# Cross attention: order of the first read-out of attended values on ScalarE and VectorE

**Profiler page.** One profiled execution on the slowest core, in us unless ns is written; L12 is line 12 of the kernel. 1 busy time (PEld: TensorE's weight loads), 2 busy tenths in 40 slices (PEclk: granted clock), 3 DMA queues, 4 the chain that ended last, 5 costly groups with the idle time before them and its releaser, 6 DMA issues.

```text
span 846.8 us, 14116 instructions
## 1 busy us (share of the span) xinstructions
PE 731.3 (86%) x5022; PEld 587.9 (69%) x5024; DVE 659.7 (78%) x1032; ACT 359.0 (42%) x950; POOL 460.5 (54%) x422
## 2 busy tenths in 40 slices
PE   5669897779689998998999899899989999999583
PEld 5558786567567786786778677687868777786461
DVE  6897889887796786869578686958777696968887
ACT  4577787643442433333233433424342442334322
POOL 4864557755573466347355735735472464445235
PEclk9999999899899999999999999999989999999886
DMA  8000000013211011000201110120102010000002
GB/s 305 2 1 1 2 1 26 19 57 112 88 51 75 1 50 50 24 10 40 74 0 50 33 41 3 46 74 0 50 0 74 0 50 12 0 25 1 1 6 94
DMA packets 9518, 32.80 MB, mean 39 GB/s; under 512 B 1296, under 2 KB 1424, under 8 KB 7056
## 3 DMA queue, kind: packets, MB, share of 16 engines
q1 hardware_dynamic: 9104, 31.37, 10.7%
q0 software_dynamic: 384, 1.05, 0.4%
HBM read 30.32 MB, written 2.10 MB: 38 GB/s over the span
## 4 chain that ended last, share of the span: by engine, by line
PE 43%; DVE 37%; issue 13%; ACT 5%; POOL 1%; DVEq 0%; DMA 0%; ACTq 0%; POOLq 0%
PE bank L337 10%; PE bank L339 9%; PE bank L338 9%; DVE rot_sb L1272 6%; PE bank L535 5%; DVE rope_s_sb L1265 4%; DVE rope_s_sb L1264 4%; DVE o2l_sb L1289 2%; DVE vdl_sb L1279 2%; ACT pT2h_sb L673 2%; DVE s_sb L1392 2%; PE both L564 1%; DVE pT2l_sb L1405 1%; PE bank L454 1%; DVE pT1l_sb L1345 1%
## 5 line engine op out<-in xcount | busy, mean ns | idle before, releaser
L337 PE MATMUL bank<-woh_sb,o2h_sb 128*128 128x512 f32 x256 | 109.9, 429 | 36.2 <-DVE o2l_sb L1289 36.2
L337 PE MATMUL bank<-xTh_sb,wqh_sb 128*128 128x512 f32 (+1 forms) x320 | 122.5, 383 | 1.0 <-DVE rope_s_sb L1265 0.7
L339 PE MATMUL bank<-xTh_sb,wql_sb 128*128 128x512 f32 (+1 forms) x320 | 119.4, 373 | 0.0
L338 PE MATMUL bank<-xTl_sb,wqh_sb 128*128 128x512 f32 (+1 forms) x320 | 119.1, 372 | 0.0
L339 PE MATMUL bank<-woh_sb,o2l_sb 128*128 128x512 f32 x256 | 104.7, 409 | 0.0
L338 PE MATMUL bank<-wol_sb,o2h_sb 128*128 128x512 f32 x256 | 104.6, 409 | 0.0
L673 ACT ACTIVATE q2h_sb<-rot_sb 128x512 bf16<-128x512 f32 x64 | 40.4, 631 | 145.6 <-DVE rot_sb L1272 145.6
L1295 DVE TENSOR_TENSOR x_sb<-x_sb,bank 128x512 f32<-128x512 f32 x64 | 43.9, 686 | 72.0 <-PE bank L339 72.0
L1272 DVE TENSOR_TENSOR rot_sb<-rot_sb,rope_s_sb 128x512 f32<-128x512 f32 x80 | 87.5, 1094 | 2.8
L337 PEld LDWEIGHTS bank<-woh_sb,o2h_sb 128*128 128x128 f32 x256 | 49.9, 195 | 55.9 <-issue 27.6
L1086 POOL TENSOR_TENSOR s_sb<-s_sb,rs_sb 128x512 f32<-128x512 f32 x30 | 30.7, 1043 | 101.4 <-DVE rs_sb L1401 101.4
(11 more groups left out here) (214 smaller groups left out, 2259.7 us busy)
## 6 DMA issues: line engine op xcount, KB each, us to landing
wq_raw_sb<-wq SPq DMA_DIRECT2D x9, 1024.0 KB, 6.8
wo_raw_sb<-wo SPq DMA_DIRECT2D x8, 1024.0 KB, 4.8
wv_raw_sb<-wv SPq DMA_DIRECT2D x9, 256.0 KB, 2.7
wk_raw_sb<-wk SPq DMA_DIRECT2D x9, 256.0 KB, 2.9
x_sb<-x SPq DMA_DIRECT2D x8, 256.0 KB, 7.4
wq_raw_sb<-ctxT SPq DMA_DIRECT2D x2, 1024.0 KB, 6.4
out<-x_sb SPq DMA_DIRECT2D x8, 256.0 KB, 2.0
s_sb<-mask SPq DMA_DIRECT2D x4, 128.0 KB, 5.4
```

The lines of the kernel that those rows point to most:

```text
L337: nc.tensor.matmul(o, lhs[0], rhs[0], start=first, stop=False)
L338: nc.tensor.matmul(o, lhs[0], rhs[1], start=False, stop=False)
L339: return nc.tensor.matmul(o, lhs[1], rhs[0], start=False, stop=last)
```

**Starting point.**

- median of three runs: 852.03 us
- profiled execution, its own time: 848.6 us
- its span: 846.8 us
- TensorE matmul busy: 731.3 us (86%)
- VectorE busy: 659.7 us (78%)
- GpSimd busy: 460.5 us (54%)
- ScalarE busy: 359.0 us (42%)
- TensorE before the out projection (L337), idle until `o2l_sb` (L1289): 36.2 us
- L1272, sum of a rotation, x80: 87.5 us, mean 1094 ns
- L1289, low part of attended values, x32: 1205/1224/1225 ns (min/median/max)

**Computes.**

```python
x = x + _L0_attn_ref(_layernorm(x), L0_attn_Wq, L0_attn_Wk, L0_attn_Wv, L0_attn_Wo)
x = x + _L0_xattn_ref(_layernorm(x), ctx_4096, ctx_4096, pos_BxS2, mask_BxSxS2_ik0, ...)
x = x + _L0_ffn_ref(_layernorm(x), qweight_t, wscale, bias)

def _L0_xattn_ref(query, key, value, position_ids, src_mask, Wq, Wk, Wv, Wo):
    # query, key, value [16, 64, 512]; 32 query heads, 8 key/value heads of 128
    q, k, v = heads(query @ Wq), heads(key @ Wk), heads(value @ Wv)
    q = q * cos + _rotate_half(q) * sin
    k = k * cos + _rotate_half(k) * sin
    scores = jnp.einsum('bhqd,bhkd->bhqk', q, repeat(k)) / jnp.sqrt(128.)
    attn = jax.nn.softmax(jnp.where(mask == 0, -1e9, scores), axis=-1)
    x = jnp.einsum('bhqk,bhkd->bhqd', attn, repeat(v))
    return heads_joined(x) @ Wo
```

**Change tried.** On ScalarE, `out_hi2(i - 1, 0)` moves from behind the middle part of query 1 and the two weight pieces to a place ahead of `query(2)`, the high part of the third rotation. On VectorE, `lo(0)` moves from behind `turn(3)` to a place ahead of it, right behind the sum of the third rotation (`combine(a2, i, hf, 2)`). TensorE, GpSimd and the sync engine keep their lists, and no instruction is added or taken away.

```diff
@@ ScalarE, step2 @@
                 if not first:
                     probs_hi(i - 1, 0)
                     probs_hi(i - 1, 1)
+                    out_hi2(i - 1, 0)
                 query(2)
                 middle(i, hf, 1)
                 next_piece(2)
                 next_piece(3)
-                if not first:
-                    out_hi2(i - 1, 0)
                 query(3)
                 middle(i, hf, 2)
                 query(4)
@@ VectorE, step2 @@
                     probs_lo(i - 1, 0)
                     probs_lo(i - 1, 1)
                 combine(a2, i, hf, 2)
+                lo(0)
                 turn(3)
-                lo(0)
                 turn(4)
                 add(0)
                 lo(1)
```

**Predicted.** The prediction took the loop between VectorE and TensorE as the bound, with the second low part later by 0.85 or 0.8 us a step: about 12 us over 14 steps, giving 863 us, range 853 to 869.

**Outcome.** Change in run time: +1.8%.

The kernel after takes 869.24 us (median of four runs, 863.81 to 871.81) against 853.32 us: a ratio of 1.0182, interval 1.012 to 1.0244. It is slower, as forecast. The 869.24 us lie at the upper edge of the predicted 853 to 869 us and 6 us above the most likely value; taken as the ratio, on the 852.03 us that the kernel before was first given as, they are 867.5 us. The change costs 15.9 us where the forecast had 11. The traces of the kernel after come from its slowest execution, 871.81 us.

A forecast was written before the change was run, and what follows sets the result against it.

The forecast's parts named there:

- the path: The loop of a cross step: VectorE's low parts release TensorE's out projections, after which TensorE's scores release VectorE again.
- first hand-over: First low part, VectorE to TensorE: ready about two microseconds earlier, so TensorE's 1.58 us idle before it goes.
- the second had only 0.5 us in hand: Second low part, VectorE to TensorE: some 1.35 us later against about 0.5 us in hand, so 0.85 us more per step.
- the saved wait: TensorE's saved 1.58 us before the first out projection was to return as a longer wait before the third.
- VectorE's idle time: VectorE, before the first low part: about 1.35 us idle awaiting the high part, with both rotations later.
- GpSimd's subtractions: VectorE's fourth sum escapes them, 0.8 us less; the last sum, 0.69 us before, meets two and loses about as much.
- the steps with `hf` 1: There VectorE's wait is shorter, about 0.8 us, but GpSimd is busier with weight pieces: 0.8 us more per step taken.
- the price of lateness: Cost of the later second low part: 0.85 us or 0.8 us per step, about 12 us over 14 steps.
- the rivals: Strongest: last sum avoids GpSimd too, about 849 us; chance faster by over 0.5% 0.06, within 0.5% 0.14.

**Why the prediction was right in direction, and where its sum was off.**

**The main cause.** The kernel got slower, 869.24 us against 853.32, and the larger part of that, about 9 of 16 us, is TensorE's clock, which fell more often; the rest is that the second read-out of attended values comes later in each step. The change took out one wait of TensorE, before the first out projection of a step, and put another in its place, before the third; behind that one the granted clock then fell in each of the 14 steps of the loop (traced execution). With ten extra matmuls in the new wait, and everything else as in the kernel after, the time was 850.24 us in place of 869.24, and the clock stayed at 1.00 over the loop: 19.0 us by the clock. The rest is the second low part of the attended values, which comes later: with the waits filled in both kernels the new order took 850.24 us and the old 843.27, so 7.0 us. The kernel before itself loses about 853.3 - 843.3 = 10 us to the clock (12 us if its 855.49 us from beside that measurement are taken). So of the 16 us that the change costs about 7 are lateness, and about 9 are that the kernel after loses more to the clock (19 us) than the kernel before (10 us). These are differences of medians, and the kernel before alone spreads over 8 us, so the 9 may be off by two or three, down to an even split.

**Right: the path.** The prediction said that the first hand-over from VectorE to TensorE gets shorter, that the second had only 0.5 us in hand, and that the saved wait returns before the third out projection. TensorE's wait of 1.58 us before the first projection (in steps with `hf` 0, those in which no weights are split) is gone, and one of 2.44 us stands before the third; in steps with `hf` 1 it is 3.1 us before the third in place of 2.88 us before the first.

**Right: VectorE's idle time is what makes the second low part late.** 1.35 us of idle time in front of the first low part were worked out for the step with `hf` 0, 1.42 us measured. With the move made on VectorE alone, without the earlier read-out on ScalarE, this idle time was 2.13 and 3.17 us, and two steps took 78.4 us at full clock in place of 74.7. With the three products of the fourth rotation put into that idle time two steps took 74.8 us and the kernel 844.57 us, against 850.24 us for the kernel after with only its wait filled. The move on ScalarE alone took 850.38 us, so it does no harm.

**Right for one step in two: GpSimd.** The prediction let the fourth sum of a rotation on VectorE escape GpSimd's subtractions and the last one meet them. In steps with `hf` 0 both happened (0.69 and 1.38 us). The Trainium skill, GPSIMD Engine Reference, section Specifications, says that GpSimd's interface to SBUF is shared with VectorE, with contention for VectorE instructions that have two SBUF inputs. The traces agree: the sums of `rot_sb` and `rope_s_sb` take 0.69 us alone and mostly 1.3 to 1.9 beside GpSimd, while the products with an operand in PSUM stay at 0.66 to 0.70.

**Missed in size: the steps with `hf` 1.** About 0.8 us of idle time in front of the first low part, and 0.8 us more per step, were taken; 0.20 us of idle time were measured. The attended values were there earlier than estimated: the last of their matmuls began at 466.82 in the kernel before, a good microsecond before VectorE's third sum was done (468.00). And in such steps the last sum had often met GpSimd already in the old order (1.84 us in the step around 400 us); in the new one it takes 1.39 us. From the end of the third sum to the second low part it is 10.55 us now, against 10.87 in that step before and about 10.0 in one where the last sum had run alone. By these spacings the lateness comes mainly from the steps with `hf` 0, where it was 9.96 us and is now 11.11. In all the price of lateness was put at 0.8 to 0.85 us a step, some 12 us. Measured with full clock it is 7.0 us over the kernel: from the second low part of the first loop step to that of the last step, 14 steps on, the filled kernels take 526.9 us (255.51 to 782.36) in the new order and 519.8 us (256.01 to 775.76) in the old, which is 0.5 us a step.

**Missed: the clock.** "TensorE's saved 1.58 us returns as a longer wait before the third out projection" treated the wait as time alone. Neither the sum nor the rivals had a term for what stands behind it: after TensorE had been idle the granted clock of the third projection was 0.64, and it took 4.6 us (453.49 to 458.08) in place of 3.0 (441.75 to 444.73). Two steps take 78.4 us in the kernel after and 75.4 us with the wait filled, so 1.5 us a step.

**The number.** That the most likely value is only 6 us off is in part luck. The price of lateness had been put 5 us too high, and the clock, 9 us net, was not in the sum at all; the two misses offset each other in part (12 - 5 + 9 = 16 us). The kernel before was also measured 1.3 us slower (853.32 us) than the 852.03 us that the forecast started from.

The Trainium skill, TensorE: Matmul & The Clock Gate, section "HAM oscillation — how this bites in real kernels", tells of a loop that is throttled anew in each turn, and prices it at half the throttled time. The runs here agree roughly. With two levels, half and full, the time at the lower one in the traced executions is 870.0 x (1 - 0.933) x 2 = 117 us in the kernel after and 848.3 x (1 - 0.960) x 2 = 68 us with the wait filled, and half the difference is an estimate of 24 us by that page; the medians differ by 19.0 us and the two spans by 21.7 us. The measurement decides.

**What to carry to other kernels.**

Before an in-order engine reads a result earlier, look at when the result is there: a read-out moved ahead of work that could have run meanwhile turns into idle time for everything behind it, and splitting that work around it (three products, read-out, sum) kept the early hand-over without it. Where a change lengthens or moves a wait of TensorE in a loop, allow for two prices: the wait's own length, and a stretch at the lower clock that may stand behind it (1.5 us a step here). Read the granted clock of just the stretch after the wait, not of the whole span. Matmuls that nobody reads, put in such a wait, separate the two prices.

**What the runs showed of the hardware that was not expected.**

- Idle TensorE time and loss of clock don't go together by length. The clock stayed at 1.00 over 225 to 525 us in the kernel before, which waits 1.58 and 2.88 us in its steps; in the second half of its loop it fell four times, behind waits of 1.87 to 2.89 us. In the kernel with the VectorE move alone it stayed up behind many waits of 2.44 to 2.80 us and fell behind others of the same length. In the kernel after it fell in every step of the loop, after 2.44 and 3.13 us. What decides between them was not settled here, so why just the new place of the wait costs the clock in each step stays open; that filling it gives the clock back is shown.
- The kernel before paid for it as well, in its traced execution in the second half of the loop alone (0.97 against 1.00), and unevenly: 849.1 to 857.0 us over 19 runs, the shortest with a mean clock of 0.958 and the nine longest with 0.942 to 0.946. Kernels whose traced clock stayed at 1.00 in the loop kept closer together: 843.2 to 844.8 us with its wait filled and 844.0 to 845.6 us with the read-out between products and sum, four runs each, and 848.1 to 852.1 us over ten runs for the kernel after with its wait filled.
- Ten matmuls more per step, 150 in all, made the kernel after 19 us faster.
